# The expert phase of an attention and mixture-of-experts kernel, written out for all eight experts in place of a loop on the engines

## The chip, the cores and the metric

The kernel runs on one core of a Trainium2 chip. The metric is the device time of one execution, in microseconds (us): 3088.27 us before the change, the median of 3 runs (3083.89 to 3091.68).

## What is computed

The input x is 4 x 2048 tokens of 512 float32 numbers. After a layer norm, each token goes through two branches: a gated linear attention (s), and a feed-forward layer of 8 experts (the f of the last line), of which each token uses one. Only the experts' part is touched here:

```python
h = _gelu(jnp.einsum('ecd,edf->ecf', buf, W1) + b1[:, None, :])
expert_out = jnp.einsum('ecf,efd->ecd', h, W2) + b2[:, None, :]
gathered = expert_out[routes, jnp.minimum(pos_tok, capacity - 1)]
final = jnp.where(keep[:, None], gathered, xs)
...
x = x + s * silu(f)
```

Each expert takes up to 1024 tokens (8192 / 8), with W1 512 x 2048 and W2 2048 x 512.

## The kernel before

The program has two phases. `phase_a` computes the norm, the attention and the routing, and leaves tables in HBM (`xs_tab`, `s_tab`, `tok_tab`, `drop_tab`). `phase_b`, the expert phase, then computes the experts, and is the only one that the change touches. Every engine has a program of its own, written by hand, and the five meet only at semaphores; `after(eng, semaphore, count)` is a wait that is left out for a count of zero or less.

In `phase_b` one expert is done in 2 passes (`a`) of 512 tokens, and each pass goes through 16 column tiles (`f`) of the hidden layer; `u = 2 e + a` numbers the passes. For each `f`, TensorE runs `layer1` of the next tile (12 matmuls, line 1273, into bank `o` or `kv`) and then `layer2` of this one (12 matmuls, line 1286, into banks `pj0`, `pj1`, `kt`, `sc`). Every float32 operand is split in a high and a low part, so each product is three matmuls. ScalarE does the gelu (line 1347) and the high parts of the hidden tile and of the weights (lines 1349, 1318, 1322). VectorE does the low parts (`hid_lo`, line 1391; `w_lo`, lines 1382 and 1386), takes the sums out of the four banks at the end of a pass (`y`, line 1468), and multiplies the rows of output. In the middle of a pass TensorE also turns the next pass's tokens (line 1261, 16 transposes). SyncE loads the next expert's weights in four chunks and the rows `base_x`, `base_s`, `base_f`; GpSimd gathers and scatters rows by token number.

All five engine programs pass one function, `body(e, last)`, to the helper `experts` (line 1136). It writes the body out for expert 0, then makes a loop on the engine for experts 1 to 6 (line 1139, `eng.Fori`, so one copy of the body that is run six times, with five jumps back to its start), and writes the body out once more for expert 7. Inside the loop `e` is a register: counts in the waits and the positions of DMAs are computed on the engine from it (lines 137 to 150, `after`, `row`, `column`). The loops are not synchronized with each other; each engine jumps back when it has issued its own body. In `body` of TensorE the first work of an expert is `layer1` of tile 1, since tile 0 was done at the end of the expert before.

Of the kernel before, what the change touches and what calls it, by code (L numbers as in the profile page):

```python
# [136 lines left out]
def after(eng, semaphore, count):  # L137

    if not (isinstance(count, int) and count <= 0):
        eng.wait_ge(semaphore, count)  # L140
# [923 lines left out]
def phase_b(nc, ctx, bank, ident, first, xf, outf, xs_tab, s_tab, tok_tab, drop_tab, W1, b1, W2, b2):  # L1064
    NTOK, D = xf.shape
    E, _, FF = W1.shape
# [66 lines left out]
    w2_e = W2.rearrange("e (f p) d -> e p f d", p=P)  # L1133
    b2_e = b2.rearrange("e (a d) -> e a d", a=1)

    def experts(eng, body):

        body(0, False)
        with eng.Fori(1, E - 1) as e:
            body(e, False)  # L1140
        body(E - 1, True)

    pool_held, sp_held, dve_held = sem("pool_held"), sem("sp_held"), sem("dve_held")
    block = ctx.enter_context(nc.Block())
# [4 lines left out]
    @block.sync  # L1149
    def _(sp):  # L1150
        sp.dma_start(b1_rows[:, :], b1.rearrange("e (f p) -> (e f) p", p=P)).then_inc(b1_loaded, 16)

        def load(e, first):

            for c in range(NCH):
                fs, fd = slice(c * CH * P, (c + 1) * CH * P), slice(c * CH, (c + 1) * CH)
                if not first:
                    k = FT * (PASSES * e - 1) + CH * (c + 1)
                    sp.wait_ge(w1_lo_ready, k)
                    sp.sem_inc(sp_held, 1)  # L1160
                    sp.wait_ge(w2_lo_ready, k)
                    sp.sem_inc(sp_held, 1)

                after(sp, raw_loaded[c % 2], 32 * (NCH // 2 * e + c // 2))
                sp.sem_inc(sp_held, 1)
                sp.dma_start(w1_raw[:, :, fs], row(w1_e, e)[:, :, fs]).then_inc(raw_loaded[c % 2], 16)
                sp.sem_inc(sp_held, 1)
                sp.dma_start(w2_raw[:, fd, :], row(w2_e, e)[:, fd, :]).then_inc(raw_loaded[c % 2], 16)
            if not first:
                sp.wait_ge(b2_ready, e)  # L1170
            sp.sem_inc(sp_held, 1)
            sp.dma_start(b2_row[:, :], row(b2_e, e).partition_broadcast(P)).then_inc(b2_loaded, 16)

        load(0, True)

        def base_rows(u, a):

            after(sp, base_scattered, 16 * ST * u)
            sp.sem_inc(sp_held, 1)
            sp.dma_start(drop[a][:, :, :], row(drop_u, u)).then_inc(drop_loaded, 16)  # L1180
            for t in range(ST):
                for dst, src in ((base_x, x_i), (base_s, s_i), (base_f, xs_i)):
                    sp.sem_inc(sp_held, 1)
                    sp.dma_start(dst[:, t, :], row(src, ST * u + t)).then_inc(base_loaded[t], 16)

        def body(e, last):
            for a in range(PASSES):
                u = PASSES * e + a
                base_rows(u, a)
                if not (last and a == PASSES - 1):  # L1190
                    after(sp, tok_copied, u)
                    sp.sem_inc(sp_held, 1)
                    sp.dma_start(tok[1 - a][:, :], row(tok_u, u + 1)).then_inc(tok_loaded, 16)
            if not last:
                load(e + 1, False)

        experts(sp, body)

    @block.gpsimd
    def _(pool):  # L1200

        pool.memset(x_rows[:, :, :], 0.0).then_inc(rows_cleared, 1)
        pool.memset(s_rows[:, :, :], 0.0).then_inc(rows_cleared, 1)
        pool.wait_ge(rows_cleared, 2)

        def gather(dst, table, numbers, done):
            pool.sem_inc(pool_held, 1)
            for t in range(ST):
                pool.indirect_dma_start(out=dst[:, t, :], out_offset=None, in_=table,
                                        in_offset=bass.IndirectOffsetOnAxis(ap=numbers[:, t:t + 1].bitcast(U32), axis=0),  # L1210
                                        bounds_check=NTOK - 1, oob_is_err=False).then_inc(done, 16)

        def store_rows(u):

            for t in range(ST):
                pool.wait_ge(y_done, ST * u + t + 1)
                pool.sem_inc(pool_held, 1)
                pool.indirect_dma_start(out=outf, out_offset=bass.IndirectOffsetOnAxis(ap=tok_out[:, t:t + 1].bitcast(U32), axis=0),  # L1218
                                        in_=x_rows[:, t, :], in_offset=None, bounds_check=NTOK - 1, oob_is_err=False).then_inc(y_scattered, 16)

        def body(e, last):
            for a in range(PASSES):
                u = PASSES * e + a
                if not (last and a == PASSES - 1):
                    pool.wait_ge(tok_loaded, 16 * (u + 2))
                    pool.wait_ge(t_filled, KC * (u + 1))
                    gather(xg, xs_tab, tok[1 - a], xs_gathered)
                if not (isinstance(u, int) and u == 0):
                    store_rows(u - 1)
                    pool.wait_ge(y_scattered, 16 * ST * u)  # L1230
                pool.sem_inc(pool_held, 1)
                pool.tensor_copy(tok_out[:, :], tok[a][:, :]).then_inc(tok_copied, 1)
                pool.wait_ge(tok_copied, u + 1)
                gather(x_rows, xf, tok_out, rows_gathered)
                gather(s_rows, s_tab, tok_out, rows_gathered)
                pool.wait_ge(drop_loaded, 16 * (u + 1))
                for t in range(ST):
                    pool.wait_ge(base_ready, ST * u + t + 1)
                    pool.sem_inc(pool_held, 1)
                    pool.indirect_dma_start(out=outf, out_offset=bass.IndirectOffsetOnAxis(ap=drop[a][:, t // 2, t % 2:t % 2 + 1].bitcast(U32), axis=0),  # L1240
                                            in_=base_x[:, t, :], in_offset=None, bounds_check=NTOK - 1, oob_is_err=False).then_inc(base_scattered, 16)
                if last and a == PASSES - 1:
                    store_rows(u)

        experts(pool, body)
        pool.wait_ge(base_scattered, 16 * ST * E * PASSES)
        pool.wait_ge(y_scattered, 16 * ST * E * PASSES)

    @block.tensor
    def _(pe):  # L1250
# [52 lines left out]
                        layer1(u + 1, 1 - a, 0)  # L1303
                    layer2(u, f)

        experts(pe, body)

    @block.scalar
    def _(act):
# [55 lines left out]
        split_w2(0, 0)  # L1365
        for k in range(KC):
            turned(0, 0, k)
        experts(act, body)

    @block.vector  # L1370
    def _(dve):
# [62 lines left out]
        def body(e, last):  # L1434
            for a in range(PASSES):
                u = PASSES * e + a
                final = last and a == PASSES - 1
                for f in range(FT):
                    k = FT * u + f
                    if TURN <= f - 1 < TURN + KC and not final:  # L1440
                        turned(u + 1, 1 - a, f - 1 - TURN)
                    if f == 2 and a == 0:
                        after(dve, hid_ready, FT * u)
                        take_b1(e, 1)
                    if f == FT - 2 and a == 1 and not last:
                        dve.wait_ge(hid_ready, FT * u + FT // 2)
                        take_b1(e + 1, 0)
                    if f > 0:
                        split_hid(k, f)
                    if f < FT - 2 or not final:  # L1450
                        split_w1(k + 2, (f + 2) % FT)
                    if f < FT - 1 or not final:
                        split_w2(k + 1, (f + 1) % FT)
                    if f in ROWS_AT and not (isinstance(u, int) and u == 0):
                        for t, part in ROWS_AT[f]:
                            routed_row(u - 1, t, part)
                    for n in (2 * (f - 7), 2 * (f - 7) + 1):
                        if 0 <= n < 3 * ST:
                            base_row(u, n // 3, n % 3)
                    if f == FT - 1 and a == 0:  # L1460
                        halve_b2(e)
                if not final:
                    split_hid(FT * (u + 1), 0)
                dve.wait_ge(b2_ready, e + 1)
                dve.wait_ge(y_filled, FT * (u + 1))
                after(dve, y_scaled, ST * u)
                for t in range(ST):
                    dve.scalar_tensor_tensor(y[:, t, :], ybank[t][:, :], 0.5 / GELU_R, b2_half[:, :], ALU.mult, ALU.add).then_inc(y_emptied, 1)  # L1468
                if final:
                    for t in range(ST):  # L1470
                        for part in range(3):
                            routed_row(u, t, part)
# [5 lines left out]
            turned(0, 0, k)  # L1478
        take_b1(0, 0)
        split_hid(0, 0)  # L1480
        experts(dve, body)


# [25 lines left out]
```

## Time and profile before

| | |
|---|---|
| time, median of 3 runs | 3088.27 us (3083.89 to 3091.68) |
| time of the profiled execution | 3074.72 us |
| its span, first to last instruction | 3073.0 us |
| TensorE busy, share of the span | 95% |
| VectorE, ScalarE, GpSimd | 73%, 58%, 31% |
| mean granted TensorE clock | 0.978 of full speed |

The span is the stretch that the trace covers; 1.7 us of the execution's own time lie outside it. The names of engines in the trace are PE (TensorE matmul), PEld (its weight load), DVE (VectorE), ACT (ScalarE), POOL (GpSimd) and SP (SyncE). A q behind a name (PEldq, DVEq) is the engine's sequencer, which reads the instructions and hands them to the engine's queue. Tiles are named without buffer numbers, and w1 and w2 are both shown as `w`.

In the rows below, a timeline gives start, duration, engine, line, operation and tiles, and in brackets how long the engine was idle before it and what ended that. A matmul's duration overlaps the next one's, so two matmuls in a row start closer together than one lasts. A window gives its two ends and length, then the busy time (and count) of PE, PEld, DVE, ACT and POOL in it, then the granted TensorE clock as a share of full speed (2.4 GHz, so 0.50 is 1.2 GHz), the DMA engines' share and GB/s. DMA queues of kind "instruction" bring the engines' own programs: packets, MB, share.

### The profile page before, as it was taken

The numbers are of one execution on the slowest core, as the hardware profiler recorded it, in microseconds if no ns is written. First come the engines' busy times: TensorE is split into PE (matmuls) and PEld (weight loads), VectorE is DVE, ScalarE is ACT, GpSimd is POOL, SyncE is SP. The second block draws the span as 40 slices with busy tenths as digits, with TensorE's granted clock in tenths as the row PEclk, the third lists the DMA queues.
The fourth block names the chain that finished last, engine by engine and source line by source line (L and its number), as shares of the span: only waits on it lengthen the run. The fifth ranks groups of instructions, "written<-read, shape, count | busy, mean of one in ns | idle before, by whom it ended". The sixth has DMA issues, their size and how long they took to land. (4 is left out here: it accounts for less than half of the span.)

```text
span 3073.0 us, 75749 instructions
## 1 busy us (share of the span) xinstructions
PE 2927.9 (95%) x29109; PEld 2533.4 (82%) x29109; DVE 2230.3 (73%) x4690; ACT 1786.4 (58%) x3256; POOL 955.5 (31%) x1239
## 2 busy tenths in 40 slices
PE   6999999999999999999959999999999999999997
PEld 5888888888888888888848888787887878878886
DVE  5899988999998999999934655555555555555555
ACT  4666666766776676776624555454454544545553
POOL 3333433334344244344322221222221222221212
PEclk9999999999999999999969999999999999999998
DMA  3332332322323323323243433434132342433321
GB/s 95 73 90 65 91 89 62 94 72 81 91 64 93 87 66 92 91 65 92 82 167 98 135 123 124 144 97 169 55 134 84 108 149 82 134 124 132 135 79 64
DMA packets 219715, 305.27 MB, mean 99 GB/s; under 512 B 53391, under 2 KB 103183, under 8 KB 219376
## 3 DMA queue, kind: packets, MB, share of 16 engines
q1 hardware_dynamic: 191728, 243.69, 26.6%
q0 software_dynamic: 27648, 56.81, 6.3%
q8 instruction: 244, 4.00, 0.6%
q14 instruction: 95, 0.78, 0.1%
HBM read 225.70 MB, written 68.26 MB: 96 GB/s over the span
## 5 line engine op out<-in xcount | busy, mean ns | idle before, releaser
L474 PE MATMUL bank_pj<-xT_hi,wT_hi 128*128 128x256 f32 x2048 | 606.6, 296 | 3.0 <-issue 2.2
L476 PE MATMUL bank_pj<-xT_hi,wT_lo 128*128 128x256 f32 x2048 | 584.0, 285 | 2.6 <-issue 2.4
L475 PE MATMUL bank_pj<-xT_lo,wT_hi 128*128 128x256 f32 x2048 | 584.9, 286 | 1.1 <-issue 1.1
L1391 DVE TENSOR_TENSOR hid_lo<-hid,hid_hi 128x512 fp32r<-128x512 f32 x256 | 177.4, 693 | 455.8 <-ACT hid_hi L1349 455.8
L474 PEld LDWEIGHTS bank_pj<-xT_hi,wT_hi 128*128 128x128 f32 x2048 | 397.4, 194 | 20.0 <-issue 13.3
L475 PEld LDWEIGHTS bank_pj<-xT_lo,wT_hi 128*128 128x128 f32 x2048 | 398.3, 195 | 2.9 <-issue 2.8
L476 PEld LDWEIGHTS bank_pj<-xT_hi,wT_lo 128*128 128x128 f32 x2048 | 397.8, 194 | 3.0 <-issue 3.0
L1386 DVE TENSOR_TENSOR w_lo<-w_raw,w_hi 128x512 fp32r<-128x512 f32 x256 | 177.3, 693 | 169.3 <-ACT w_hi L1322 169.3
L1322 ACT CAST w_hi<-w_raw 128x512 fp32r<-128x512 f32 x256 | 159.2, 622 | 217.7 <-PE bank_sc L1286 217.7
L1347 ACT ACTIVATE hid<-bank_kv,b_e 128x512 f32<-128x512 f32 x128 | 88.3, 690 | 261.9 <-PE bank_kv L1273 261.9
L921 DVE SCALAR_TENSOR_TENSOR kv<-pre,cw,kv 128x256 f32<-128x256 f32 x512 | 224.7, 480 | 6.8
L1218 POOL DMA_INDIRECT out<-x_rows,btok_out x64 | 69.6, 1088 | 507.5 <-DVE x_rows L1420 506.9
L1347 ACT ACTIVATE hid<-bank_o,b_e 128x512 f32<-128x512 f32 x128 | 88.3, 690 | 237.8 <-PE bank_o L1273 237.8
L1273 PE MATMUL bank_kv<-bxT_hi,w_hi 128*128 128x512 f32 x512 | 206.8, 404 | 16.6 <-DVE w_lo L1382 13.6
L1273 PE MATMUL bank_o<-bxT_hi,w_hi 128*128 128x512 f32 x512 | 203.2, 397 | 1.5 <-DVE bxT_lo L1378 1.5
L1273 PE MATMUL bank_kv<-bxT_hi,w_lo 128*128 128x512 f32 x512 | 203.4, 397 | 0.0
L1273 PE MATMUL bank_kv<-bxT_lo,w_hi 128*128 128x512 f32 x512 | 203.2, 397 | 0.0
L1273 PE MATMUL bank_o<-bxT_hi,w_lo 128*128 128x512 f32 x512 | 200.2, 391 | 0.0
L1273 PE MATMUL bank_o<-bxT_lo,w_hi 128*128 128x512 f32 x512 | 200.1, 391 | 0.0
L1286 PE MATMUL bank_pj<-w_hi,hid_hi 128*128 128x512 f32 x512 | 199.9, 390 | 0.0
L998 POOL TENSOR_TENSOR og<-og,sz 128x512 f32<-128x512 f32 x64 | 81.9, 1279 | 378.0 <-DVE og L811 378.0
L1286 PE MATMUL bank_pj<-w_lo,hid_hi 128*128 128x512 f32 x512 | 199.4, 389 | 0.0
(246 smaller groups left out, 7800.3 us busy)
## 6 DMA issues: line engine op xcount, KB each, us to landing
w_raw<-in_W SPq DMA_DIRECT2D x64, 1024.0 KB, 7.2
xg<-in_x SPq DMA_DIRECT2D x32, 512.0 KB, 5.1
EB<-e_tab SPq DMA_DIRECT2D x256, 64.0 KB, 3.1
qbd<-qc SPq DMA_DIRECT2D x256, 64.0 KB
cumbc<-cum_tab SPq DMA_DIRECT2D x128, 128.0 KB, 2.9
xs_tab<-xs SPq DMA_DIRECT2D x32, 512.0 KB, 4.0
vbd<-v_tm SPq DMA_DIRECT2D x256, 64.0 KB, 2.0
s_tab<-s_sb SPq DMA_DIRECT2D x64, 256.0 KB
```

Source lines behind the costliest of these rows:

```text
L474: pe.matmul(dst, ah, bh, start=i == 0, stop=False)
L475: pe.matmul(dst, ah, bl, start=False, stop=False)
L476: mm = pe.matmul(dst, al, bh, start=False, stop=i == len(pairs) - 1)
L921: dve.scalar_tensor_tensor(y[:, j, :], pre[c][:, j, k:k + GT], cw[:, 2 * c + j, k:k + 1], y[:, j, :], ALU.mult, ALU.add).then_inc(conv_ste ...
L998: pool.tensor_tensor(og[:, :, :], og[:, :, :], sz[:, :, part * P:(part + 1) * P], ALU.mult).then_inc(og_ready, 1)
L1218: pool.indirect_dma_start(out=outf, out_offset=bass.IndirectOffsetOnAxis(ap=tok_out[:, t:t + 1].bitcast(U32), axis=0), in_=x_rows[:, t, :] ...
L1273: mm = pe.matmul(hbank[i][:, :], w[i][:, c, :], xt[a][:, c, :], start=(n == 0), stop=(n == 3 * KC - 1))
L1286: mm = pe.matmul(ybank[t][:, :], h[i][:, tk], w[i][:, :], start=(f == 0 and n == 0), stop=(f == FT - 1 and n == 2))
L1322: act.copy(w2_hi[f % 2][:, :], w2_raw[:, f, :]).then_inc(w2_hi_ready, 1)
L1347: act.activation(hid[i][:, :], hbank[i][:, :], ACT.Gelu, bias=b1_e[:, f:f + 1], scale=GELU_R).then_inc(hid_ready, 1)
L1386: dve.tensor_tensor(w2_lo[f % 2][:, :], w2_raw[:, f, :], w2_hi[f % 2][:, :].bitcast(F32), ALU.subtract).then_inc(w2_lo_ready, 1)
L1391: dve.tensor_tensor(hid_lo[f % 2][:, :], hid[f % 2][:, :], hid_hi[f % 2][:, :].bitcast(F32), ALU.subtract).then_inc(hid_lo_ready, 1)
```

## The change

The helper no longer gets an engine; it calls the body eight times while the program is built, so that `e` is always a number. The loop of line 1139, its counters, branches and register arithmetic are gone, and the body stands eight times in each engine's program in place of three times.

```diff
-    def experts(eng, body):
-
-        body(0, False)
-        with eng.Fori(1, E - 1) as e:
-            body(e, False)
-        body(E - 1, True)
+    def experts(body):
+
+        for e in range(E):
+            body(e, e == E - 1)
...
-        experts(pe, body)
+        experts(body)
```

The other four engines' calls change in the same way. After it all lines below 1139 have a number that is 2 lower.

On TensorE, where the loop's end stood (behind the last layer2 matmuls of an expert, ahead of layer1 of tile 1 of the next), the program before reads:

```order
L1286 MATMUL bank_sc<-w_lo,hid_hi 128x512
L1286 MATMUL bank_sc<-w_hi,hid_lo 128x512
L1139 REGISTER_ALU
L1139 COMPARE_AND_BRANCH
L1273 MATMUL bank_kv<-bxT_hi,w_hi 128x512 [waits hid_ready,w1_lo_ready]
L1273 MATMUL bank_kv<-bxT_lo,w_hi 128x512
```

and the changed program, between experts 1 and 2:

```order
L1284 MATMUL bank_sc<-w_lo,hid_hi 128x512
L1284 MATMUL bank_sc<-w_hi,hid_lo 128x512
L1271 MATMUL bank_kv<-bxT_hi,w_hi 128x512 [waits hid_ready,w1_lo_ready]
L1271 MATMUL bank_kv<-bxT_lo,w_hi 128x512
L1271 MATMUL bank_kv<-bxT_hi,w_lo 128x512
```

The order of the matmuls and what they wait for is the same; the register operation and the branch are gone.

On VectorE the same place (the four sums of the last pass, then the low parts of the next expert's weights) was:

```order
L1391 TENSOR_TENSOR hid_lo<-hid,hid_hi 128x512 [waits y_filled]
L1468 SCALAR_TENSOR_TENSOR y<-bank_pj,b_half 128x512 [waits y_scaled,y_filled,b2_ready]
L1468 SCALAR_TENSOR_TENSOR y<-bank_pj,b_half 128x512
L1468 SCALAR_TENSOR_TENSOR y<-bank_kt,b_half 128x512
L1468 SCALAR_TENSOR_TENSOR y<-bank_sc,b_half 128x512
L1139 REGISTER_ALU
L1139 COMPARE_AND_BRANCH
L1382 TENSOR_TENSOR w_lo<-w_raw,w_hi 128x512 [waits w1_hi_ready]
L1386 TENSOR_TENSOR w_lo<-w_raw,w_hi 128x512 [waits w2_hi_ready]
```

and is now:

```order
L1389 TENSOR_TENSOR hid_lo<-hid,hid_hi 128x512 [waits y_filled,hid_hi_ready]
L1466 SCALAR_TENSOR_TENSOR y<-bank_pj,b_half 128x512 [waits y_scaled,y_filled,b2_ready]
L1466 SCALAR_TENSOR_TENSOR y<-bank_pj,b_half 128x512
L1466 SCALAR_TENSOR_TENSOR y<-bank_kt,b_half 128x512
L1466 SCALAR_TENSOR_TENSOR y<-bank_sc,b_half 128x512
L1380 TENSOR_TENSOR w_lo<-w_raw,w_hi 128x512 [waits w1_hi_ready]
L1384 TENSOR_TENSOR w_lo<-w_raw,w_hi 128x512 [waits w2_hi_ready]
```

Here too nothing changes its place; the waits on `hid_hi_ready`, which stood on a register operation, stand on the instruction itself.

## Rows read from the trace of the kernel before

**Rows 1.** The page: span, busy shares, the chain that ended last.

```profile
span 3073.0 us, 75749 instructions
PE 2927.9 (95%) x29109; PEld 2533.4 (82%) x29109; DVE 2230.3 (73%) x4690; ACT 1786.4 (58%) x3256; POOL 955.5 (31%) x1239
...
PE 47%; DVE 1%; issue 0%; DMA 0%; POOL 0%; ACT 0%; DVEq 0%; SPq 0%; POOLq 0%
```

**Rows 2.** Waits of TensorE in the expert phase (us in total, times, longest).

```profile
PE bank_kv L1273 <- DVE w_lo L1382: 13.6, 4, 3.5
PE bank_kv L1273 <- issue: 3.0, 1, 3.0
PE bank_o L1273 <- DVE bxT_lo L1378: 1.5, 1, 1.5
```

**Rows 3.** Timeline of DVE (start us, us): `b_half`, once per expert.

```profile
1692.03 0.42 DVE L1426 TENSOR_SCALAR b_half<-b_row 128x512 f32<-128x512 f32 x1
1869.84 0.42 DVE L1426 TENSOR_SCALAR b_half<-b_row 128x512 f32<-128x512 f32 x1
2054.06 0.42 DVE L1426 TENSOR_SCALAR b_half<-b_row 128x512 f32<-128x512 f32 x1
2238.38 0.42 DVE L1426 TENSOR_SCALAR b_half<-b_row 128x512 f32<-128x512 f32 x1
2420.87 0.42 DVE L1426 TENSOR_SCALAR b_half<-b_row 128x512 f32<-128x512 f32 x1
2603.96 0.42 DVE L1426 TENSOR_SCALAR b_half<-b_row 128x512 f32<-128x512 f32 x1
2787.98 0.42 DVE L1426 TENSOR_SCALAR b_half<-b_row 128x512 f32<-128x512 f32 x1
2965.80 0.42 DVE L1426 TENSOR_SCALAR b_half<-b_row 128x512 f32<-128x512 f32 x1
```

**Rows 4.** Line 1139, the loop's branches (ns min/median/max, first and last start).

```profile
L1139 ACTq COMPARE_BRANCH  x6: 40/45/45, 1957.6 to 2875.7; - x6
L1139 PEldq COMPARE_BRANCH  x6: 83/7166/7275, 1958.8 to 2876.9; - x6
L1139 DVEq COMPARE_BRANCH  x6: 50/56/67, 1963.2 to 2881.3; - x6
```

**Rows 5.** Line 1139 in the window 1965.9 to 1967.

```profile
L1139 PEldq COMPARE_BRANCH  x1: 7224/7224/7224, 1958.8 to 1958.8; - x1
```

**Rows 6.** Timeline of PE at the first jump back.

```profile
1962.50 0.39 PE L1286 MATMUL bank_sc<-w_hi,hid_lo 128*128 128x512 f32 x1
1966.28 0.77 PE L1273 MATMUL bank_kv<-bxT_hi,w_hi 128*128 128x512 f32 x1 [3.39 <-DVE w_lo L1382]
```

**Rows 7.** Windows: in and after that gap (PEclk: granted clock).

```profile
1962.80:1966.30 3.50, 0.11 (x2) 0.06 (x1) 3.32 (x6) 0.62 (x1) 0.00 (x0) 0.85 1.05 399
1966.30:1972.10 5.80, 5.80 (x14) 4.56 (x15) 0.37 (x1) 0.33 (x1) 0.00 (x0) 0.50 0.78 280
1972.10:1980.00 7.90, 7.90 (x36) 6.50 (x35) 3.13 (x6) 5.01 (x9) 4.06 (x4) 1.00 0.42 110
```

**Rows 8.** Timeline of PE and of DVE at the third jump back.

```profile
2334.48 0.76 PE L1273 MATMUL bank_kv<-bxT_hi,w_hi 128*128 128x512 f32 x1 [3.05 <-issue]
...
2333.92 0.68 DVE L1382 TENSOR_TENSOR w_lo<-w_raw,w_hi 128x512 fp32r<-128x512 f32 x1
```

**Rows 9.** Timeline of PE where expert 0, written out, ends.

```profile
1784.46 0.39 PE L1286 MATMUL bank_sc<-w_lo,hid_hi 128*128 128x512 f32 x1
1784.69 0.39 PE L1286 MATMUL bank_sc<-w_hi,hid_lo 128*128 128x512 f32 x1
1784.91 0.39 PE L1273 MATMUL bank_kv<-bxT_hi,w_hi 128*128 128x512 f32 x1
```

**Rows 10.** DMA queues, window 1610 to 1955, then 1955 to 2880 (packets, MB, share).

```profile
q8 instruction: 13, 0.21, 0.2%
q14 instruction: 8, 0.07, 0.1%
...
q8 instruction: 45, 0.74, 0.3%
```

**Rows 11.** Windows: the phase before, expert 0 written out, from expert 6 on.

```profile
0.00:1589.00 1589.00, 1488.96 (x22713) 1345.01 (x22714) 1402.72 (x3386) 1057.58 (x2039) 620.19 (x907) 0.98 0.31 81
...
1607.30:1785.00 177.70, 177.70 (x801) 147.18 (x800) 94.27 (x148) 90.49 (x151) 38.11 (x38) 1.00 0.40 128
...
1607.30:1960.00 352.70, 352.70 (x1588) 292.11 (x1587) 196.91 (x310) 179.54 (x300) 80.15 (x80) 1.00 0.39 128
...
2706.00:3050.00 344.00, 344.00 (x1542) 284.96 (x1541) 197.20 (x310) 175.34 (x293) 80.73 (x80) 1.00 0.31 100
```

**Rows 12.** Timelines of DVE and PE: tile 0 of expert 1.

```profile
1783.85 0.69 DVE L1391 TENSOR_TENSOR hid_lo<-hid,hid_hi 128x512 fp32r<-128x512 f32 x1 [2.83 <-ACT hid_hi L1349]
...
1787.63 0.39 PE L1286 MATMUL bank_pj<-w_hi,hid_hi 128*128 128x512 f32 x1
```

More of the change, by code:

```diff
@@ L1195, in body @@
                 load(e + 1, False)
-        experts(sp, body)
+        experts(body)
     @block.gpsimd
@@ L1243, in body @@
                     store_rows(u)
-        experts(pool, body)
+        experts(body)
         pool.wait_ge(base_scattered, 16 * ST * E * PASSES)
@@ L1304, in body @@
                     layer2(u, f)
-        experts(pe, body)
+        experts(body)
     @block.scalar
@@ L1367, in _ @@
             turned(0, 0, k)
-        experts(act, body)
+        experts(body)
     @block.vector
@@ L1480, in _ @@
         split_hid(0, 0)
-        experts(dve, body)
+        experts(body)
 _ARGS = {
```

## The prediction

> **What bounds the kernel now.** I read the page first, for which engine the end hangs on. TensorE is busy for 95% of the span, more than any other engine, and it holds most of the chain that ended last [rows 1]. So time can come only out of what TensorE waits for or does slowly. The windows show that the first 1589 us are the other phase, which the change leaves alone; the expert phase begins after that. Where expert 0 is written out, TensorE is busy 177.70 of 177.70 us at full clock [rows 11].
>
> Next come TensorE's waits in the expert phase. There are three rows, and the two at bank kv are 4 + 1 = 5 waits of together 16.6 us [rows 2]. The loop jumps back five times, so it is worth laying the one beside the other. The piece that occurs once per expert, `b_half` on VectorE, serves as a ruler [rows 3]. Its seven distances are 177.81, 184.22, 184.32, 182.49, 183.09, 184.02 and 177.82 us. The first has expert 0's end and the entry to the loop in it, the last the loop's exit, and the five between have one jump back each. A distance without a jump is 177.8 us on both sides; every distance with one is longer, by 4.7 to 6.5 us.
>
> Line 1139 shows why. ACT's branch takes at most 45 ns and DVE's at most 67 ns, but PE's has a median of 7166 ns, and 83 ns as its smallest, the one of the six that isn't taken [rows 4]. The jump at 1958.8 took 7224 ns, so TensorE's sequencer handed out nothing until about 1966.0 [rows 5]. TensorE had matmuls queued until 1962.50 and started the next at 1966.28, with 3.39 us of idle time [rows 6]. In the 5.8 us behind the gap the granted clock is 0.50, and after that 1.00 again [rows 7]. So each jump costs twice: an empty TensorE, and then a slow one.
>
> The waits view puts four of the five gaps down to `w_lo` of VectorE [rows 2]. I don't believe it. At the third jump TensorE started at 2334.48, while the `w_lo` that ended at the other gaps' ends ran from 2333.92 for 0.68 us, thus until 2334.60 [rows 8]. TensorE did not wait for that one, and the order shows that its layer1 waits on the same two semaphores before and after. The profile names the piece that ended nearest to the moment when PE's branch returned.
>
> **The change, part by part.** (1) It removes five taken branches on TensorE. The price comes from the ruler, since that holds the idle time and the slow clock together: from 1869.84 to 2787.98 are 918.14 us for five experts [rows 3]. Five at 177.81 would be 889.05 us. The difference is 29.1 us, of which 16.6 us are idle time [rows 2] and the other 12.5 us slow matmuls at the low clock. The window at the low clock makes this plausible [rows 7]: 5.8 us at half speed lose 2.9 us, and five such would be 14.5 us.
>
> (2) It removes the branches of the other engines and the register operations inside the body. Branches of 40 to 67 ns [rows 4] lie beside TensorE's queue. The register work is inside the loop's experts and absent from expert 0, whose end to end in the written form TensorE was busy throughout [rows 11]; the last distance, half in the loop and half outside, is as short as the first. I count nothing.
>
> (3) It adds instructions to be brought from HBM. For TensorE that is no news: even now its program is streamed, 45 packets in the 925 us of the loop and 13 in the 345 us before [rows 10], which is 1 per 20.6 and per 26.5 us. The surplus in the loop is 45 - 925/26.5 = 10 packets, two per jump, and goes away. For the other four, the queue q14 has 8 packets in the 345 us before the first jump and none in the loop [rows 10]: their loop bodies stay on the chip, and will now be fetched. In expert 0 and 1 they were fetched too, and TensorE stood still for none of it: no wait of TensorE is left that the jumps or the start don't explain [rows 2], and the first distance is 177.81 us. That cover is the slack ahead of layer2: `hid_lo` of tile 0 of expert 1 ended at 1783.85 + 0.69 = 1784.54, and layer2 started on it at 1787.63, 3.1 us later [rows 12]. A fetch below 3.1 us is free; I count nothing, with the upper bound under the rivals. In bytes it is little: 0.07 MB in 345 us.
>
> (4) Nothing is moved in the order on any engine. SyncE and GpSimd issue the same DMAs behind the same semaphores. What they could lose is the 6 us of rest per expert in which loads went on; but expert 0 to expert 1 had no such rest and no wait on weights.
>
> The sum on the profiled execution is 3074.7 - 29.1 = 3045.6 us. The runs shown have a median 13.6 us above that execution, for a reason that one trace doesn't show. I carry it over: 3088.3 - 29.1 = **3059 us**, 0.9% less.
>
> A rule of the Trainium skill fits this row, and another one contradicts it. The Trainium skill ("Runtime: NRT & Kernel Launch", Instruction fetch mechanics) says that a taken branch whose target is not among the blocks held on the chip stops the engine until the target has been fetched by DMA; by that rule, the trace agrees, with 7.2 us on PE alone, and the gain would be the sum above. The Trainium skill ("Advanced Engine Details and Errata", Control Flow Timing) gives about 108 ns for a compare-and-branch; by that figure five of them would be an estimated 0.5 us and the time 3088 us. The branches of ACT and DVE are near it, PE's are not.
>
> **The rivals.** *The gap stays and changes its owner.* If VectorE's chain at an expert's end, four sums and then `w_lo`, were what holds TensorE, as the waits view says [rows 2], then it stands in the changed program just as before, and the time is 3088 us, no change. For it speaks the row itself, four times. Against it: the third jump, where TensorE started before that `w_lo` had ended [rows 8], and the end of expert 0 [rows 9], where the same pieces stand in the same order and TensorE goes from 1784.69 to 1784.91 without a gap.
>
> *The slow clock is not the jumps' doing.* If the drops to 0.50 come of themselves in a stream of full matmuls, then only the idle time returns: 3088.3 - 16.6 = 3071.7 us. For it: the changed phase is an uninterrupted stream of 1.4 ms, and the longest stretch of it to be seen here is 352.7 us, from 1607.3 to 1960 [rows 11]. Against it: that stretch and the one of 344 us at the other end, both without a jump, are at 1.00 [rows 11], and the drop of the clock comes right behind a gap [rows 6, 7].
>
> *The other engines' fetches become the stall.* This is the case on the slow side. If a block of ACT's or DVE's program stopped its sequencer as long as PE's jump, 7.2 us, TensorE would wait 7.2 - 3.1 = 4.1 us each time. The 8 packets in 345 us [rows 10] make 21 in the 925 us of the former loop, so 86 us lost against 29 gained: 3145 us. It decides from a stall of about 4.5 us (21 x 1.4 us = 29 us). Against it: those same 8 packets cost nothing in experts 0 and 1.
>
> *The jumps cost more in the timed runs.* If the 13.6 us between the profiled execution and the median lay in the jumps, the gain would be 42.7 us and the time 3045.6 us. Nothing in one trace speaks for or against it.
>
> **How the numbers follow.** The forecast has 0.78, the slow clock 0.07, larger jumps 0.07, the unmoved gap 0.04, the fetches 0.04. A change under 0.3%, 9 us, can't be told from none by this kernel's measurement. The first three are faster: 0.92; then 0.04 same and 0.04 slower. The range runs from the case of the larger jumps to that of the slow clock, 3046 to 3071 us, and leaves out the last two.
>
> **What would show it.** Right, if TensorE's waits at bank kv are gone, line 1139 has no rows, the seven distances of `b_half` are all 177.8 us, and the granted clock is 1.00 from 1607 to the end of the stream; q8 then has 10 packets fewer, and q14 some 20 more. Distances of about 180 us with drops of the clock would point to the second rival; gaps at layer2 with `hid_lo` as releaser, away from the experts' ends, to the third; gaps of 3.4 us at the same places to the first. The prediction is wrong above all if a program that is longer in all five engines costs somewhere else, in the first phase or at its end, where I expect nothing.

## The result, and the profile after

| | before | after |
|---|---|---|
| time, median | 3089.19 us (6 runs, 3081.98 to 3091.68) | 3060.57 us (6 runs, 3055.92 to 3572.94) |
| ratio | | 0.991, 95% interval 0.9895 to 0.9926 |
| profiled execution | 3074.72 us | 3055.92 us |
| its span | 3073.0 us | 3054.2 us |
| mean granted TensorE clock | 0.978 | 0.983 |

The changed kernel is faster by 0.9%, or 28.6 us between the medians. One of its six runs took 3572.94 us at a mean clock of 0.75; the ratio leaves it out, and the median of the other five is 3059.63 us. The forecast was 3059 us.

The page of the changed kernel, with busy shares, instruction queues and the chain that ended last, reads:

```profile
span 3054.2 us, 74158 instructions
PE 2920.1 (96%) x29109; PEld 2530.2 (83%) x29109; DVE 2228.6 (73%) x4690; ACT 1787.3 (59%) x3256; POOL 955.7 (31%) x1239
...
q8 instruction: 232, 3.80, 0.6%
q14 instruction: 115, 0.94, 0.1%
...
PE 47%; DMA 0%; DVE 0%; issue 0%; POOL 0%; ACT 0%; SPq 0%; POOLq 0%; DVEq 0%
```

The count of matmuls is the same as before [rows 1]. The waits of TensorE from 1650 to 3040 us have no row left, and line 1139 has no instruction. The ruler, the timeline's `b_half` of each expert on VectorE, is the row that matters most (before: [rows 3]):

```profile
1702.32 0.42 DVE L1424 TENSOR_SCALAR b_half<-b_row 128x512 f32<-128x512 f32 x1
1880.14 0.42 DVE L1424 TENSOR_SCALAR b_half<-b_row 128x512 f32<-128x512 f32 x1
2057.95 0.42 DVE L1424 TENSOR_SCALAR b_half<-b_row 128x512 f32<-128x512 f32 x1
2235.76 0.42 DVE L1424 TENSOR_SCALAR b_half<-b_row 128x512 f32<-128x512 f32 x1
...
2947.01 0.42 DVE L1424 TENSOR_SCALAR b_half<-b_row 128x512 f32<-128x512 f32 x1
```

All distances are 177.81 or 177.82 us. From first to last are 1244.69 us, where there were 1273.77 before: 29.1 us less, the sum of the prediction to a tenth. TensorE's timeline at the end of expert 1, where the first jump back stood (before: [rows 6]), and the window of the whole stream (before: [rows 7, 11]; same columns) show the same:

```profile
1972.79 0.39 PE L1284 MATMUL bank_sc<-w_hi,hid_lo 128*128 128x512 f32 x1
1973.02 0.39 PE L1271 MATMUL bank_kv<-bxT_hi,w_hi 128*128 128x512 f32 x1
```

```profile
1617.60:3033.00 1415.40, 1415.40 (x6362) 1172.30 (x6361) 812.33 (x1280) 721.33 (x1205) 331.46 (x328) 1.00 0.36 119
```

The next matmul starts 0.23 us after the last one, as in the middle of an expert, and TensorE is busy for 1415.40 of 1415.40 us at the full clock.

The span is shorter by only 18.8 us, though. The difference lies ahead of the expert phase: the first `b_half` comes at 1702.32, before it came at 1692.03. That part of the program is unchanged, and it turned out to vary; the section on the prediction comes back to it.

### The profile page after: what moved, and what is told of

It reads as the page before. It is cut to its first block and busy times, and to the rows that moved or that the text cites. A ratio compares the mean times of both kernels' runs of the same rounds, so it can differ in the third digit from the quotient of the medians.

```text
span 3054.2 us, 74158 instructions
## 1 busy us (share of the span) xinstructions
PE 2920.1 (96%) x29109; PEld 2530.2 (83%) x29109; DVE 2228.6 (73%) x4690; ACT 1787.3 (59%) x3256; POOL 955.7 (31%) x1239
## 5 line engine op out<-in xcount | busy, mean ns | idle before, releaser
L1284 PE MATMUL bank_pj<-w_hi,hid_lo 128*128 128x512 f32 x512 | 199.2, 389 | 0.0
```

Of the source, the lines that this page charges most:

```text
L1284: mm = pe.matmul(ybank[t][:, :], h[i][:, tk], w[i][:, :], start=(f == 0 and n == 0), stop=(f == FT - 1 and n == 2))
```

## The experiments

The theory: TensorE's sequencer is held for some 7 us by each jump back, because the start of the loop's body has to be fetched; what its queue doesn't cover is idle time, and the clock falls behind such a gap. The rivals: VectorE's chain at an expert's end, as the waits view says; the other engines' loops and register work; any taken branch, however near its target; the traffic of the fetches. In every kernel below, `experts` writes out expert 0 and 7 and is given, per engine, how many experts one turn of the loop holds:

```diff
-        with eng.Fori(1, E - 1) as e:
-            body(e, False)
+        if group == 0:
+            for e in range(1, E - 1):
+                body(e, False)
+        else:
+            with eng.Fori(0, (E - 2) // group) as i:
+                for j in range(group):
+                    body(i * group + j + 1, False)
```

The eight kernels ran in two sets of four (the second has the holds and act_dve_two), and beside each set the kernel before was run again: medians of 3091.08 us (15 runs) and 3090.43 us (16 runs). The distances are those of `b_half`, 177.8 us where nothing else is said.

| kernel | distances over 177.8 us | lost in the profile | median | ratio to before (95%) |
|---|---|---|---|---|
| before | 184.2, 184.3, 182.5, 183.1, 184.0 | 29.1 us | | |
| pe_written_out | none | 0 | 3061.3 us | 0.9903 (0.9867 to 0.9939) |
| pe_looped | 183.8, 184.4, 182.5, 183.2, 183.9 | 28.8 us | 3088.7 us | 0.999 (0.997 to 1.001) |
| loop_of_two | 181.8, 183.2 | 9.3 us | 3069.5 us | 0.9929 (0.9908 to 0.995) |
| short_jumps | none | 0 | 3062.3 us | 0.9905 (0.9867 to 0.9942) |
| act_dve_two | 184.6, 182.0 | 10.9 us | 3069.0 us | 0.9935 (0.9917 to 0.9952) |
| hold_7 | none | 0 | 3059.0 us, 1 run | |
| hold_10 | 5 of 179.1 to 179.3 | 6.9 us | 3067.6 us, 1 run | |
| hold_14 | 181.4, 182.9, 182.7, 182.9, 184.1 | 24.8 us | 3084.3 us | 0.9984 (0.9965 to 1.0004) |

### pe_written_out and pe_looped: whose jump is it?

```diff
+        experts(pe, body, 0)    # pe_written_out; the other four: 1
...
+        experts(pe, body, 1)    # pe_looped; the other four: 0
```

> TensorE's program written out for all experts, the other four engines' still in the loop. If only TensorE's jump back costs (the theory), the seven distances of b_half are all 177.8 us and the gain is the whole 29 us, about 3060 us. If the gap is due to VectorE's chain or to the other engines' jumps and register work (the rival), the five distances stay at 182.5 to 184.3 us and the time at about 3089 us.

> The complement: TensorE keeps its loop, the other four are written out. Theory: five distances of 182 to 185 us, gaps of 3.0 to 3.5 us on TensorE, no gain, about 3089 us. Rival: most of the 29 us are gained. If the other engines' fetches (some 20 packets more on their queue) cost anything, the two distances without a jump grow above 177.8 us.

The answer is complete on both sides: with TensorE alone written out all of the gain is there, with everything but TensorE written out none of it. The instructions of the loop's line in pe_written_out show that the others do still jump, five times each (columns: ns min/median/max, first and last start):

```profile
L1143 ACTq COMPARE_BRANCH  x6: 40/45/45, 1973.9 to 2862.9; - x6
L1143 DVEq COMPARE_BRANCH  x6: 50/56/67, 1979.5 to 2868.6; - x6
```

and in pe_looped TensorE's do as they did in [rows 4]:

```profile
L1143 PEldq COMPARE_BRANCH  x6: 83/6949/7460, 1974.1 to 2891.9; - x6
```

TensorE's waits of pe_looped from 1650 us on show how little the releaser's name is worth at such a gap. Three of the five are now put down to issue and two to `w_lo`; before, one and four [rows 2]. VectorE's work on tiles was the same, in the same order.

```profile
PE bank_kv L1278 <- issue: 9.1, 3, 3.2
PE bank_kv L1278 <- DVE w_lo L1387: 7.2, 2, 3.6
```

The two distances without a jump stay at 177.81 us in pe_looped, with the other four engines' programs fetched throughout, and in the changed kernel all seven do. So their fetches in sequence cost TensorE nothing here. The instruction queues show which jumps bring packets: from 1965 to 2890 us q8 has 45 in pe_looped and 34 in pe_written_out, and q14 has 23 and 2.

### loop_of_two: does the loss go by the number of jumps?

```diff
+        experts(pe, body, 2)    # and so for all five engines
```

> All engines loop over experts 1 to 6 in pairs: three turns, so two jumps back in place of five. Theory: two distances of about 183.6 us and five of 177.8 us, so 2/5 of the loss is left: 11.6 us above the written-out form, 3072 us. If instead each expert run in a loop carries the cost (register work), the time stays near 3089 us. VectorE's and ACT's bodies double to some 480 and 430 instructions; if these no longer stay on the chip their branches, 40 to 67 ns before, take microseconds.

Five distances are 177.8 us, and only the two with a jump are longer; experts inside the loop cost nothing by themselves. The loss was 4.0 and 5.3 us, 9.3 in sum where 11.6 was expected, since the clock did not fall behind the first gap. The unexpected part is on ACT, whose timeline at the first jump reads:

```profile
2143.39 0.62 ACT L1327 CAST w_hi<-w_raw 128x512 fp32r<-128x512 f32 x1 [0.85 <-PE bank_sc L1291]
2148.94 0.69 ACT L1352 ACTIVATE hid<-bank_o,b_e 128x512 f32<-128x512 f32 x1 [4.93 <-issue]
```

With a body of two experts ACT is silent behind its jump too. Its branch itself is still recorded with 45 ns, at 2143.46, and its next instruction comes at 2148.74, 5.3 us later; on VectorE 5.6 us pass. The branch's own duration shows the wait on PE, but not on these two. The timeline's "issue" does. TensorE lost nothing by these two silences: both its waits are its own, 7.1 us put down to issue.

### short_jumps: is it the branch or the distance?

```diff
         def body(e, last):
+            if e >= 2 and not last:
+                with pe.Fori(0, 4):
+                    pe.sem_inc(pe_held, 1)
             for a in range(PASSES):
```

> The written-out program, with a loop of four turns around one semaphore increment on TensorE alone, ahead of the matmuls of experts 2 to 6, where the jumps back were: three taken branches each time, to a target a few instructions back. If it is the distance of the target that costs (it has to be fetched), each branch takes about 0.1 us, the queue covers them and the time is 3060 us with all distances at 177.8 us. If any taken branch on TensorE costs its 7 us, the distances are near 200 us and the time near 3170 us.

The instructions of the small loop, line 1301, and the distances, all 177.81 or 177.82 us, rule out the branch as such:

```profile
L1301 PEldq COMPARE_BRANCH  x20: 76/210/230, 1977.9 to 2690.7; - x20
```

Fifteen of the twenty are taken, at 0.21 to 0.23 us each. A jump back across a body of one expert took 6.7 to 7.5 us in the kernel before and in pe_looped.

### hold_7, hold_10, hold_14: what does a held sequencer cost, without any fetch?

The same edit with 7, 10 and 14 turns.

> The written-out program, in which TensorE's sequencer turns 7 times in a small loop at the five places of the former jumps. A turn took 0.52 us in the run before, so it is held for 3.6 us, with no program to fetch. The queue lasted 3.96 us behind the jump of the kernel before, so no gap, all distances 177.8 us.

> The same with 10 turns, 5.2 us. A gap of 5.2 + 0.3 - 4.0 = 1.5 us at each of the five places, and distances of 179.3 us if the clock stays, more if the clock falls even behind a gap this short.

> The same with 14 turns, 7.2 us, as long as a jump back took. If the loss is a held sequencer and nothing else, this gives the kernel before again without any jump to a distant target: gaps of 3.4 us, a clock of 0.50 behind most of them, distances of 181 to 184 us and about 3085 to 3090 us. If the traffic of the fetches or the program's place had a part in it, the distances are at most 181.3 us and the time about 3077 us.

By the small loop's rows the sequencer was held for 3.5 to 3.6 us, 5.1 to 5.2 us and 7.2 to 7.3 us at a place. With 3.6 us nothing is lost, with 5.2 us 1.4 us per place, and with 7.2 us the kernel before is nearly back: 24.8 of the 29.1 us, and no difference in time that the interval can tell. Of the 4.3 us that are missing 0.6 are idle time (16.0 against 16.6 us), and the rest is time at the low clock. So the queue's cover, the gap and the clock account for the loss, and the traffic of the fetch isn't needed for it; whether it has a part in how long the clock stays low isn't shown. The waits of TensorE in hold_10 and hold_14:

```profile
PE bank_kv L1279 <- issue: 5.6, 5, 1.2
```

```profile
PE bank_kv L1279 <- DVE w_lo L1391: 12.9, 4, 3.3
PE bank_kv L1279 <- issue: 3.1, 1, 3.1
```

The second pair is close to that of [rows 2], 12.9 and 3.1 us against 13.6 and 3.0, in a kernel where it is known that the sequencer counted turns in that time. The name `w_lo` was a coincidence of ends.

The three windows behind the first, second and last gap of hold_14 show the other half of the price (PEclk is the third number from the end):

```profile
1980.00:1986.00 6.00, 5.96 (x26) 4.97 (x27) 1.83 (x3) 2.04 (x4) 0.00 (x0) 1.00 0.73 267
2161.30:2166.00 4.70, 4.68 (x14) 3.81 (x15) 0.61 (x2) 0.47 (x1) 0.00 (x0) 0.66 1.03 372
2709.70:2716.00 6.30, 6.30 (x15) 4.94 (x16) 0.60 (x1) 0.78 (x2) 0.11 (x1) 0.52 0.73 263
```

Behind gaps of nearly the same length, 3.1 to 3.3 us, the clock stays at 1.00 once and falls four times, and the five distances spread from 181.4 to 184.1 us accordingly. Behind hold_10's gaps of 1.0 to 1.2 us it never falls. What decides whether it does is left open.

### act_dve_two: can the others' silence reach TensorE?

```diff
+        experts(act, body, 2)    # and dve; sp, pool and pe: 0
```

> TensorE, SyncE and GpSimd written out; ACT and VectorE loop over experts 1 to 6 in pairs, two jumps back. In the run with pairs on all engines, ACT's sequencer was silent for 5.3 us and VectorE's for 5.5 us behind such a jump (0.25 us with the body of one expert). If such a silence reaches TensorE beyond its slack of 3.1 us (my third rival of the prediction, in small), two distances grow by 1 to 3 us, with a wait at layer2 on hid_lo: 3063 to 3066 us. If the queues cover it, all seven are 177.8 us and the time is 3061 us.

It can, and it cost more than expected: 6.8 and 4.1 us for two jumps. Timelines of PE, and of DVE below it, at the first one:

```profile
2156.62 0.47 PE L1291 MATMUL bank_pj<-w_hi,hid_hi 128*128 128x512 f32 x1 [0.46 <-DVE y L1473]
2162.59 0.79 PE L1278 MATMUL bank_o<-bxT_hi,w_hi 128*128 128x512 f32 x1 [2.99 <-DVE w_lo L1387]
```

```profile
2155.18 0.69 DVE L1396 TENSOR_TENSOR hid_lo<-hid,hid_hi 128x512 fp32r<-128x512 f32 x1 [5.80 <-ACT hid_hi L1354]
...
2161.85 0.69 DVE L1387 TENSOR_TENSOR w_lo<-w_raw,w_hi 128x512 fp32r<-128x512 f32 x1 [3.58 <-issue]
```

ACT is silent first, so `hid_lo` starts only at 2155.18, and behind it the sum `y` that empties bank pj; layer2 waits 0.46 us for that bank. VectorE reaches its own jump at 2155.5, is silent in its turn, and TensorE waits 2.99 us for `w_lo` of the next tile. Here the releaser's name is right: TensorE starts 0.05 us after `w_lo` ends at 2162.54. The second jump has the same two waits, 1.00 and 2.52 us. So each jump left TensorE idle for 3.5 us, more than the 1 to 3 us expected, mostly at layer1 and not at layer2. The expectation had one silence reach TensorE, at layer2. That VectorE's comes later because ACT's came first is read from the timeline; no kernel here loops one of the two alone.

The other part is the clock, which the expectation left out. The windows behind the longer wait of either jump:

```profile
2162.59:2168.09 5.50, 5.50 (x13) 4.34 (x14) 2.65 (x5) 0.00 (x0) 3.21 (x3) 0.50 0.01 0
2525.10:2530.60 5.50, 5.50 (x24) 4.54 (x25) 3.38 (x7) 1.83 (x3) 3.64 (x4) 1.00 0.35 98
```

The idle time was the same at both, and the clock fell only behind the first: hence 6.8 us at one and 4.1 at the other. The fetches can be seen on the queue too: q14 has 35 packets from 1965 to 2890 us, where the changed kernel has 24 and pe_written_out, whose ACT and VectorE jump across one expert, has 2.

## Why the prediction was right

**What bounds the kernel.** Right: TensorE's five gaps and what follows them were the whole difference. The ruler gave 29.1 us from the trace of before, and after it there are 29.1 us less.

**(1) The removed jumps.** Right, and shown from both sides by pe_written_out and pe_looped. That the waits view's `w_lo` was a coincidence was argued in the prediction from one gap of five; hold_14 shows it. The split in 16.6 us of idle time and 12.5 us of low clock is a little off. hold_10 stays at the full clock and loses 6.9 us with 5.6 us of idle time, 0.27 us more per place; most of that is the overlap of two matmuls, which the idle time of a row doesn't count. By this, an estimated 1.4 of the 12.5 us belong to the gap, and some 11 us to the low clock. The sum doesn't change, since the ruler holds both.

**(2) The other branches and the register work.** Right at nothing: pe_written_out keeps them on four engines and loses none of the gain, and loop_of_two's distances inside a turn are 177.8 us.

**(3) The added instructions.** Right at nothing. Over the whole execution q8 went from 244 packets to 232, where 10 fewer were forecast, and q14 from 95 to 115, the 20 more that were forecast.

**The carried 13.6 us.** The sum for the profiled execution was 3045.6 us, and it was 3055.9; the median was forecast at 3059 and was 3060.6. The profiled execution of before was the odd one, in the phase that nothing changed: its first `b_half` is at 1692.0 us, in the nine other profiles at 1700.1 to 1710.9. pe_looped shows it with all five jumps in place: its profiled execution is 15.0 us longer than that of before, its first `b_half` comes 15.3 us later, and its distances lose 28.8 us where before lost 29.1. So a difference like the 13.6 us lies ahead of the expert phase, the jumps have no part in it, and to carry it over was right. The prediction had nothing to show for it, though; in this it was lucky. Whoever had compared the two spans alone would have read a gain of 18.8 us. What makes the first phase vary by 19 us between executions wasn't looked into.

**The rivals.** *The gap changes its owner*: refuted, TensorE has no wait left. *The slow clock is not the jumps' doing*: refuted by 1415 us at 1.00. *The jumps cost more in the timed runs*: refuted, 28.6 us between the medians. *The other engines' fetches*: wrong for a program that is read in sequence, where they cost nothing. The mechanism does exist behind a jump across two experts: then 2 jumps cost 10.9 us, 7.0 of them idle time. The slack of 3.1 us was read for layer2; the longer waits were at layer1, for `w_lo`, whose slack the prediction didn't read.

By the Trainium skill ("Advanced Engine Details and Errata", Control Flow Timing) a compare-and-branch takes about 108 ns; PE's short jumps took 0.21 to 0.23 us, its untaken ones 0.08 us, and its long jumps about 7 us, so the figure holds for none of PE's taken branches. The rule on fetches in "Runtime: NRT & Kernel Launch" (the Trainium skill, Instruction fetch mechanics), that a jump to a target not held on the chip waits for its fetch, fits the long jumps of PE here (6.7 to 7.5 us), and those of ACT and VectorE across two experts (5.3 to 6.2 us).

## What to carry to other kernels

Look for something that happens once per turn of a loop, and compare the distances with a jump to those without; this prices the jump with everything that follows from it, to a tenth of a microsecond, and it doesn't need the right name for the wait. A loop on an engine whose jump has to fetch its target costs what the engine's queue does not cover, and on TensorE what the clock then loses as well. So write out TensorE's program first, and leave the loops of engines that go on within 0.3 us behind a jump as they are; look at when the next instruction comes, since the 50 ns of the branch say nothing on ACT and VectorE. If a long body is to stay a loop, look at what waits for it: bodies of two experts cost 10.9 us on ACT and VectorE alone, and 9.3 us on all five engines, where TensorE's own hold hid their silences.

## What was unexpected about the hardware

Whether a jump back has to fetch depends on the length of the body, also on ACT and VectorE: with bodies of one expert (223 and 279 recorded instructions per turn) they went on about 0.25 and 0.3 us after the branch began, with two experts (443 and some 556) after 5.3 to 6.0 and 5.6 to 6.2 us. Where between these the limit lies wasn't tried. The branch is recorded with 40 to 45 ns on ACT and 50 to 67 ns on VectorE in both cases, and on PE with its full 7 us.

In the expert phase hold_10's gaps of 1.0 to 1.2 us on TensorE were never followed by a lower clock, nor was act_dve_two's second one of 2.52 us. Gaps of 2.9 to 3.7 us were in 16 of 18 cases: once in loop_of_two (3.69 us of idle time) and once in hold_14 (3.28 us) the clock stayed at 1.00, while it fell behind 2.85 us in pe_looped. The length of the gap alone doesn't decide it.
